# One core, attention and feed-forward layer: the work of attention batch 0 in another order, and no matmuls on a constant tile in batches 2 and 3

### What does this kernel compute?

```python
def reference(...):
    w = L0_cond_weight[itok_B_3_7]
    h = einsum('bsi,boi->bso', x, w)
    q, k, v = h @ wq.T, h @ wk.T, h @ wv.T          # split into heads
    q = q * cos + rotate_half(q) * sin              # k likewise
    scores = einsum('bhqd,bhkd->bhqk', q, k) / sqrt(16)
    attn = softmax(where(causal, scores, NEG))
    x = x + einsum('bhqk,bhkd->bhqd', attn, v) @ wo.T
    y = einsum('bti,oi->bto', x, W) + b + (x @ A[id]) @ B[id] * 2.0
    g, u = qlinear(y, gate), qlinear(y, up)         # 4-bit weights plus rank 32
    return x + qlinear(silu(g) * u, down)
```

### Which lines change?

- The order of batch 0: ACT does the four `k_masked` first and the q work of pair 1 later; POOL's `rope_sum` and `q_lo` of pair 1 come later; DVE's `rotate(1, 1)` stands behind the maxima of batch 1; TensorE issues two scores ahead of `project(1, 5)`. The banks 0 and 7 of the projections of pair 1 are exchanged.
- The three `keep_warm(2, ...)` calls of batches 2 and 3 are left out, in both halves.
- `project_out(0, 0)` runs in batch 3 ahead of `values(3, 0)`, and `project_out(0, 1)` takes its old place.
- The adapters of sequences 1 and 2 of the first half are loaded in two parts each, and `condition` starts on each part as it lands.
- The low-rank product runs with its sequences, one per column group, in the inner loop.
- For odd batches both shift copies are issued by the sync engine; one `reciprocal` of batch 2 moves behind `attention_lo(1)`.

```diff
--- before.py
+++ after.py
@@ -31,7 +31,7 @@
 D_CHUNKS = (I_TILES + 1) // 2
 W_CHUNKS = I_TILES + D_CHUNKS
 U_CHUNKS = W_CHUNKS - I_TILES % 2
-PROJ_BANK = ((4, 5, 6), (0, 7, 1))
+PROJ_BANK = ((4, 5, 6), (7, 0, 1))
 UNITS = PROJ // 2
 S_BANK = (4, 5, 2)
 ST_BANK = (3, 6, 7)
@@ -228,6 +228,7 @@
         s_mask = sem("s_mask")
         s_warm = sem("s_warm")
         s_w0 = [sem(f"s_w0{n}") for n in range(KB)]
+        s_w12 = [sem(f"s_w12{n}") for n in range(4)]
         s_projhi = sem("s_projhi")
         s_cond = sem("s_cond")
         s_xchi = sem("s_xchi")
@@ -306,6 +307,13 @@
                 a = sp.value_load(ids_sb[0:1, i * NB + b:i * NB + b + 1], min_val=0, max_val=ADAPTERS - 1)
                 sp.dma_start(adapter[b], cond_w[bass.ds(a, 1)].rearrange("a p n -> p (a n)")).then_inc(s_wc[b], 16)
 
+            def load_halves(b):
+                a = sp.value_load(ids_sb[0:1, b:b + 1], min_val=0, max_val=ADAPTERS - 1)
+                for c in range(2):
+                    at = slice(2 * H * c, 2 * H * c + 2 * H)
+                    sp.dma_start(adapter[b][:, at], cond_w[bass.ds(a, 1), :, at].rearrange("a p n -> p (a n)")
+                                 ).then_inc(s_w12[2 * b + c - 2], 16)
+
             def load_x(i, b):
                 sp.dma_start(xres[:, :, S * b:S * b + S], xT[i, :, :, S * b:S * b + S]).then_inc(s_x[b], 16)
 
@@ -319,8 +327,8 @@
                         sp.dma_start(adapter[0][:, H * k:H * k + H],
                                      cond_w[bass.ds(a, 1), :, H * k:H * k + H].rearrange("a p n -> p (a n)")
                                      ).then_inc(s_w0[k], 16)
-                    load_adapter(0, 1)
-                    load_adapter(0, 2)
+                    load_halves(1)
+                    load_halves(2)
                     for k in range(KB):
                         sp.dma_start(raw_proj[:, k, :], proj_w[:, PROJ * P * k:PROJ * P * (k + 1)]).then_inc(s_rawp[k], 16)
                     load_adapter(0, 3)
@@ -360,7 +368,7 @@
 
                 def load_shift(b):
                     sp.wait_ge(s_shift, i * NB + b + 1)
-                    for r in range(2 if b == 1 else 1):
+                    for r in range(2 if b % 2 else 1):
                         row = 64 * r + 3
                         sp.dma_start(f(q4[row:row + 1, :, :, S * b:S * b + S]),
                                      f(shift[8 * r:8 * r + 8, b % 2, :])).then_inc(s_srow[b % 2], 16)
@@ -456,7 +464,7 @@
 
             act.dma_start(xres[:, :, :].rearrange("p k n -> p (k n)"),
                           xT[0].rearrange("p k n -> p (k n)")).then_inc(s_x[0], 16)
-            act.wait_ge(s_wc[1], 16)
+            act.wait_ge(s_w12[1], 16)
             act.dma_start(table[:, :], tables).then_inc(s_const, 16)
             act.dma_start(maskf, masks).then_inc(s_mask, 16)
             act.wait_ge(s_zeros, 1)
@@ -518,9 +526,10 @@
                     nc.scalar.activation(shift[:, b % 2, :].rearrange("p (j h n) -> p h j n", j=2, h=2),
                                          bank[at][0:NH // 2, 0:2 * S].rearrange("p (h j n) -> p h j n", j=2, h=2),
                                          ACT.Copy, scale=-1.0).then_inc(s_shift, 1)
-                    act.wait_ge(s_shift, i * NB + b + 1)
-                    act.dma_start(f(q4[67:68, :, :, S * b:S * b + S]),
-                                  f(shift[8:16, b % 2, :])).then_inc(s_srow[b % 2], 16)
+                    if b % 2 == 0:
+                        act.wait_ge(s_shift, i * NB + b + 1)
+                        act.dma_start(f(q4[67:68, :, :, S * b:S * b + S]),
+                                      f(shift[8:16, b % 2, :])).then_inc(s_srow[b % 2], 16)
 
                 def store_values(h):
                     at = S_BANK[ORDER.index(("vt", h, 0)) % 3]
@@ -582,15 +591,15 @@
                         nc.scalar.activation(exps(i, s), bank[ST_BANK[(8 * b + n) % 3]][:, :], ACT.Exp,
                                              scale=QK_SCALE).then_inc(s_exp, 1)
                         if b == 0 and n == 1:
-                            q_both(1, 1)
-                        elif b == 0 and n == 3:
                             k_masked(1, 0)
                             k_masked(1, 1)
-                            q_both(1, 2)
+                        elif b == 0 and n == 3:
+                            k_masked(1, 2)
+                            k_masked(1, 3)
+                            q_both(1, 1)
                         elif b == 0 and n == 5:
                             v_rows(1)
-                            k_masked(1, 2)
-                            k_masked(1, 3)
+                            q_both(1, 2)
                             q_both(1, 3)
                         elif b == 1 and n == 4:
                             store_shift(2)
@@ -722,15 +731,14 @@
 
                 for b in range(NB):
                     for n in range(NKV):
-                        if b == 0 and n == 2:
+                        if b == 0 and n == 4:
                             rope_sum(1, 1)
                             rope_sum(1, 2)
-                        elif b == 0 and n == 4:
+                        elif b == 0 and n == 6:
                             q_lo(1, 1)
-                        elif b == 0 and n == 6:
-                            q_lo(1, 2)
                             rope_sum(1, 3)
                         elif b == 1 and n == 0:
+                            q_lo(1, 2)
                             q_lo(1, 3)
                         elif b == 2 and n == 0:
                             pool.wait_ge(s_pv, i * (NB - 1) + 1)
@@ -910,7 +918,6 @@
                 sum_k(1)
                 for n in (8, 9):
                     read(n)
-                rotate(1, 1)
 
                 todo = iter([n for n in range(FIRST, len(ORDER)) if ORDER[n][:2] not in SCALAR_READS])
 
@@ -934,6 +941,7 @@
                         reciprocal(b, j)
 
                 read_next(5)
+                rotate(1, 1)
                 rotate(1, 2)
                 read_next(3)
                 read_next(2)
@@ -944,9 +952,9 @@
                 read_next(4)
                 reciprocals(1, (0, 1, 2, 3))
                 normalise(1)
-                reciprocals(2, (0, 1))
+                reciprocals(2, (0,))
                 attention_lo(1)
-                reciprocals(2, (2, 3))
+                reciprocals(2, (1, 2, 3))
                 normalise(2)
                 attention_lo(2)
                 b = NB - 1
@@ -971,7 +979,7 @@
                     resident_lo(2)
                     dve.wait_ge(s_lzero, 1)
                 for b in range(NB):
-                    dve.wait_ge(s_lh, i * NB + b + 1)
+                    dve.wait_ge(s_lh, i * NB + NB)
                     block_b = lorah[32 * b:32 * b + 32, S * b:S * b + S]
                     turned = bank[4][32 * b:32 * b + 32, 0:S]
                     nc.vector.tensor_copy(block_b, turned).then_inc(s_lhhi, 1)
@@ -1078,15 +1086,20 @@
                         return mm(input_out(o // 2, b // 2)[:, o % 2, S * (b % 2):S * (b % 2) + S], w[:, k, P * o:P * o + P],
                                   xres[:, k, tokens], start=(k == 0), stop=(k == KB - 1))
 
-                    if i == 0 and b == 0:
+                    if i == 0 and b < 3:
 
                         for first in range(2):
                             for k in range(KB):
-                                pe.wait_ge(s_w0[k], 16)
+                                if b == 0:
+                                    pe.wait_ge(s_w0[k], 16)
+                                else:
+                                    pe.wait_ge(s_w12[2 * b - 2 + k // 2], 16)
                                 for o in (first, first + 2):
-                                    block(o, k)
+                                    last = block(o, k)
+                                    if b == 1 and first and k == KB - 1:
+                                        last.then_inc(s_cond, 1)
                         return
-                    pe.wait_ge(s_wc[b], i * 16 + 16 if b else 16)
+                    pe.wait_ge(s_wc[b], i * 16 + 16 if b == 3 else 16)
                     for o in range(KB):
                         for k in range(KB):
                             last = block(o, k)
@@ -1251,35 +1264,13 @@
                     scores_turned(8 * b + 2 * p)
                     scores_turned(8 * b + 2 * p + 1)
 
-                def batch(b, after):
-
-                    pair(b, 0)
-                    if b == 0:
-                        project(1, 5)
-                    issue_next(after[0])
-                    if b:
-                        sums(b - 1, 1)
-                    else:
-                        pe.wait_ge(s_cos, (2 * i + 1) * UNITS + 2)
-                    pair(b, 1)
-                    issue_next(after[1])
-                    if b:
-                        values(b - 1, 1)
-                    pair(b, 2)
-                    issue_next(after[2])
-                    if b > 1:
```

(58 more changed lines are left out.)

### Where does the old version spend its time?

The page is one execution under the profiler, slowest core; times in us unless marked ns, Lnnn a source line. Parts: engine busy times, 40 slices in busy tenths (PEclk is TensorE's granted clock), DMA queues, the critical chain, the costliest instruction groups (busy, mean ns, idle before and its releaser), DMA issues.

```text
span 363.4 us, 5609 instructions
## 1 busy us (share of the span) xinstructions
PE 346.1 (95%) x2049; PEld 260.8 (72%) x2049; DVE 231.3 (64%) x358; ACT 169.6 (47%) x321; POOL 151.3 (42%) x167
## 2 busy tenths in 40 slices
PE   7899989899999999999999998889999999999995
PEld 3888833238788888888899985332798888888884
DVE  0166858767775599993431677695643658999524
ACT  0458266666522576663000617666520346777300
POOL 7127876864920033332033617777391003333400
PEclk9999989999999999999999999999999999999999
DMA  7954232470323334335085333333203333334003
GB/s 277 396 240 166 83 119 84 193 243 2 138 93 117 116 124 149 133 123 197 0 251 213 101 119 118 103 118 92 87 0 117 115 115 116 117 118 132 11 1 115
DMA packets 22636, 46.82 MB, mean 129 GB/s; under 512 B 2514, under 2 KB 13906, under 8 KB 21202
## 3 DMA queue, kind: packets, MB, share of 16 engines
q1 hardware_dynamic: 22034, 44.97, 35.7%
q10 hardware_dynamic: 576, 1.51, 1.2%
HBM read 36.37 MB, written 2.10 MB: 106 GB/s over the span
## 4 chain that ended last, share of the span: by engine, by line
PE 72%; POOL 6%; DVE 6%; DMA 5%; ACT 5%; SPq 3%; issue 2%; ACTq 0%; DVEq 0%; POOLq 0%
PE bank L1357 11%; PE bank L1358 11%; PE bank L1056 7%; PE bank L1057 6%; PE bank L1058 6%; PE bank L1388 5%; PE bank L1387 5%; PE bank L1199 3%; PE bank L1078 3%; DMA slots<-in_proj_w_dram 3%; DVE nrm L871 3%; POOL ring L746 3%; PE bank L1362 3%; ACT ring L582 2%; DMA stage<-in_cond_w_dram 2%
## 5 line engine op out<-in xcount | busy, mean ns | idle before, releaser
L1358 PE MATMUL bank<-arena,wf 128*128 128x512 f32 x176 | 69.0, 392 | 0.0
L1357 PE MATMUL bank<-arena,wf 128*128 128x512 f32 x176 | 68.9, 391 | 0.0
L746 POOL TENSOR_SCALAR_AFFINE_SELECT ring<-ring 128x512 f32<-128x512 f32 x64 | 41.0, 666 | 18.8 <-ACT ring L582 18.5
L582 ACT ACTIVATE ring<-bank 128x512 f32<-128x512 f32 x64 | 34.4, 594 | 16.0 <-PE bank L1175 14.3
L625 ACT ACTIVATE wf<-stage 128x512 fp32r<-128x512 int32 x32 | 19.9, 630 | 46.1 <-PE bank L1362 41.5
L769 POOL TENSOR_TENSOR xc<-slots,xc 128x512 fp32r<-128x512 f32 x8 | 11.0, 1373 | 72.2 <-ACT xc L642 72.2
L1357 PEld LDWEIGHTS bank<-arena,wf 128*128 128x128 f32 x176 | 33.0, 188 | 7.4
L1358 PEld LDWEIGHTS bank<-arena,wf 128*128 128x128 f32 x176 | 33.0, 188 | 7.3
L851 DVE TENSOR_REDUCE mx<-bank 128x4 f32<-128x512 f32 (+1 forms) x48 | 30.7, 682 | 10.3 <-PE bank L1149 7.8
L1013 DVE SCALAR_TENSOR_TENSOR slots<-slots 128x512 f32<-128x512 f32 x22 | 34.6, 1574 | 0.8
L871 DVE RECIPROCAL nrm<-bank 128x128 f32<-128x128 f32 x32 | 28.5, 926 | 9.8 <-PE bank L1199 9.8
(11 more groups left out here) (146 smaller groups left out, 824.9 us busy)
## 6 DMA issues: line engine op xcount, KB each, us to landing
stage<-in_gu_q_dram SPq DMA_DIRECT2D x22, 512.0 KB, 3.5
stage<-in_dn_q_dram SPq DMA_DIRECT2D x10, 512.0 KB, 3.3
stage<-in_cond_w_dram SPq DMA_DIRECT2D x4, 1024.0 KB, 9.3
arena<-arena SPq DMA_DIRECT2D x32, 128.0 KB, 2.1
raw<-in_cond_w_dram SPq DMA_DIRECT2D x3, 1024.0 KB, 6.7
arena<-slots SPq DMA_DIRECT2D x16, 128.0 KB, 2.1
stage<-in_c_w_dram SPq DMA_DIRECT2D x2, 1024.0 KB, 5.1
out_dram<-slots SPq DMA_DIRECT2D x8, 256.0 KB, 5.1
```

Of the source, the lines that this page charges most:

```text
L582: nc.scalar.activation(exps(i, s), bank[ST_BANK[(8 * b + n) % 3]][:, :], ACT.Exp, scale=QK_SCALE).then_inc(s_exp, 1)
L746: nc.gpsimd.affine_select(out=p, in_=p, compare_op=ALU.is_ge, fill=0.0, base=0, pattern=[[0, GROUPS], [1, S]], channel_multiplier=-1).then ...
L1357: mm(ps[w][:, :], wt[:, w, k, :], xb[:, 0, k, :], start=(k == 0), stop=False)
L1358: mm(ps[w][:, :], wt[:, w, k, :], xb[:, 1, k, :], start=False, stop=(k == KB - 1))
```

### How fast was the old version?

| what | value |
|---|---|
| time, median of 3 runs | 365.74 us (365.56 to 366.65) |
| time of the profiled execution | 365.47 us |
| its span | 363.4 us |
| busy: PE, DVE, ACT, POOL | 346.1, 231.3, 169.6, 151.3 us |
| batch 0 of the first half: first transposed scores to the end of the last sums | 44.27 to 57.76 us |
| the same in the second half | 219.53 to 233.02 us |
| granted TensorE clock, 50 to 55 us | 0.66 |
| granted TensorE clock, 225 to 230 us | 1.00 |

### What was expected?

Matmuls wait on other engines in each half's attention stage, batch 0 being an interlock of DVE, POOL and ACT. Per half +1.6 - 0.69 - 0.54 - 1.2 = -0.8; twice, -1.7 us: 364.1 us, range 361.0 to 367.3.

### What happened to the run time?

Slower: a run takes 1.6% more time than it did.

The changed kernel takes 371.68 us (370.76 to 372.74, four runs) against 365.71 us for the kernel before beside it: a ratio of 1.016, 95% interval 1.012 to 1.020. It is about 6.0 us slower. The profiled execution took 371.65 us; its span is 369.6 us instead of 363.4.

A forecast was written before the change was run, and what follows sets the result against it.

The forecast's parts named there:

- the gains that were to outweigh it: Per half: shift copy 0.69 us, two constant passes 0.54 us and low-rank instructions 1.2 us saved, against batch 0's +1.6 us.
- Batch 0, +1.6 us a half: Batch 0 of each half: pair 1's later second rotation delays the last pair of exponentials from 54.72 to 56.3 us.
- Batch 3's shift copy, 0.69 us: Attention stage of each half: ACT no longer issues this copy, taking 0.69 us off the chain of waits.
- two constant passes, 0.54 us a half: Attention stage of each half: the two constant passes on the chain of waits go, saving 0.54 us.
- The output projection moved into batch 3, 0 us: Batch 3: the moved projection fills a wait, but POOL's splits then set the pace, so 0 us gained.
- The low-rank product, 1.2 us a half: Its 32 instructions, 2.39 us, should take about 1.2 with four column groups side by side, saving 1.2 us a half.
- The start, 0 us: Kernel start: halved adapter loads change no bytes and the projection weights' landing still sets the start, so 0 us.
- The slower case: Late rotation also holds values passes and next scores; batch 0 costs 3.5 us a half, 367.9 us; chance of slower 0.26.

### Why was the prediction wrong?

It said 364.1 us, in a range of 361.0 to 367.3; the kernel took 371.68. The mechanism that it named for batch 0 was right but for a wait that it left out, and so its size was not; the gains that were to outweigh it mostly did not come; and the start was not zero.

**The main cause is the place of the second rotation of pair 1 on DVE, behind the maxima and the shift of batch 1.** With that one line put back in the changed kernel, it took 365.93 us beside 365.92 for the kernel before: 5.75 us of the loss of 6.0. What else changed about cancels: 1.3 us lost with the loads in parts, 1.56 us gained behind the attention of the second half. The rotation gives two of the rotated q of pair 1. POOL sums them, ACT splits them, and ACT's queue holds the last four exponentials of batch 0 behind that. ACT stood idle for 3.57 us in front of the first split, TensorE had no new exponentials to sum, and batch 0 grew from 13.58 to 16.26 us in the first half and from 13.57 to 16.39 in the second.

**Batch 0, +1.6 us a half: mis-sized; it was +2.7 and +2.8.** The prediction followed the rotation to the end of its rope sums (the additions on POOL) and then added ACT's own work of 4.0 us up to the last exponentials. Timeline of the kernel before, then of the changed kernel, first half:

```profile
53.95 0.42 ACT L494 ACTIVATE arena<-slots 128x256 fp32r<-128x256 f32 x1 [1.16 <-POOL slots L689]
```

```profile
55.82 0.42 ACT L502 ACTIVATE arena<-slots 128x256 fp32r<-128x256 f32 x1 [3.57 <-POOL slots L698]
...
57.24 1.22 POOL L754 TENSOR_SCALAR_AFFINE_SELECT ring<-ring 128x512 f32<-128x512 f32 x2 [0.77 <-ACT ring L591]
...
58.43 0.72 POOL L703 TENSOR_TENSOR slots<-slots,arena 128x256 fp32r<-128x256 f32 x1
...
59.12 0.73 POOL L698 TENSOR_TENSOR slots<-slots 128x256 f32<-128x256 f32 x1
...
59.88 0.42 ACT L502 ACTIVATE arena<-slots 128x256 fp32r<-128x256 f32 x1 [1.19 <-POOL slots L698]
```

The first part held: ACT's first split began 8.37 us after the first transposed scores, and 8.1 had been said. The second left out that POOL, too, works in order: the rope sum for the last q (59.12) stands on POOL behind two masks and a subtraction, and ACT waited another 1.19 us for it. The kernel before had a wait of nearly the same length there, 1.16 us, which its trace shows and the sum did not carry along. ACT's work was 3.6 us instead of 4.0, and the rest began 0.3 late: 1.6 + 0.3 - 0.4 + 1.2 gives 2.7 us.

**Batch 3's shift copy, 0.69 us, and two constant passes, 0.54 us a half: failed.** Of these 1.23 us, 0.3 to 0.4 came. Both pieces did leave the chain of waits. What stands there now is POOL, with two masks, 1.24 us for the low part of batch 0's attention output, and four more masks, 5.3 us in a row. TensorE waits for the last of them with the second sums of batch 2; below, the changed kernel, then the same with six constant passes a half put back:

```profile
78.98 1.06 PE L1212 MATMUL bank<-ring,ones 128*32 128x512 f32 x8 [1.02 <-POOL ring L754]
```

```profile
77.19 1.06 PE L1212 MATMUL bank<-ring,ones 128*32 128x512 f32 x8 [0.36 <-POOL ring L754]
```

Counted from the first reciprocal behind batch 0 of the first half, these sums began after 15.60 us in the kernel before, 15.27 in the changed kernel, and 15.22 with the passes put back, which only shortened TensorE's wait. So POOL sets this point. A piece on the chain is worth at most what the next engine in line is short of it.

**The output projection moved into batch 3, 0 us: missed by 0.4.** From those sums to the first reciprocal of batch 3 TensorE now works without a wait, with two products of the output projection of 1.62 us each where one stood, and the stretch took 9.50 us instead of 9.11 in both halves. So batches 1 to 3 came out as long as before, 24.77 and 24.70 us against 24.71: what was gained ahead of those sums was lost behind them. This is read from the timelines; the move was not tried alone.

**The low-rank product, 1.2 us a half: right in one half.** Its 32 instructions take 1.01 us instead of 2.39, so the saving of 1.38 us was a little better than said. In the second half it shows: from the first reciprocal of batch 3 to the end of the span 1.56 us are gone. In the first half the chain goes past it on other engines. The chain of waits of the changed kernel:

```profile
102.53 1.27 ACT guB L458
103.80 1.17 ACT dnA L460 x3
...
105.00 1.59 DVE guB L791
...
106.76 1.50 DVE dnA L792
...
111.00 0.50 PE bank L1347
```

Only the first half splits the resident weights there, and TensorE waits 0.94 us, up to 111.00, for what DVE does behind that work. From the first reciprocal of batch 3 to this use of the product's result it took 22.83 us before and 22.52 after. The Trainium skill, in "TensorE: Matmul & The Clock Gate", section "Measured speedup vs the span model", gives 2.38 times for three column tiles side by side. This trace shows 2.39 / 1.01, that is 2.4 times, though for four groups, and over an order that had used the groups one after another.

**The start, 0 us: failed.** With the adapters of sequences 1 and 2 loaded in parts and nothing else changed, the kernel before went from 365.54 to 366.81 us, a ratio of 1.0036 (1.0012 to 1.0059). The prediction counted bytes only. From 8 to 14 us the parts moved at 304 GB/s where whole loads moved at 384, and the projection weights, queued behind them, landed at 21.8 us instead of 20.2. The Trainium skill, in "DMA: Bandwidth & Descriptors", section "Measured (HBM→SBUF, 128 partitions, SWDGE, issued from GpSimd)", advises transfers of at least 1 MiB. This trace points the same way with parts of half that size, though here another engine issued them. The changed kernel's profile lost 3.25 us at the start, since TensorE had also waited and then ran from 24 to 28 us at a granted clock of 0.57. For the whole kernel the parts cost 1.3 us in the median, and with whole loads the changed kernel took 370.43 us, 1.25 less: part of what the start loses comes back between the halves.

**The slower case was named, with the right culprit and another path.** The sentence on the other side had a late rotation that holds the values passes and the next scores, at 3.5 us a half and 367.9 us. The values passes did wait 1.70 us for it, but the chain of waits goes by POOL and ACT. The loss a half was smaller, 2.75, but its time still assumed all the gains.

**The constant passes and the clock are not the cause.** With the passes missing the clock in batches 2 and 3 was 1.00; with them back the kernel took 372.36 us. Six such passes inside the wait of batch 0 gave 373.59 us: ACT still waited 3.57 us. The last sums of batch 0 in the changed kernel, first and second half:

```profile
62.57 1.06 PE L1212 MATMUL bank<-ring,ones 128*32 128x512 f32 x8 [0.21 <-POOL ring L754]
```

```profile
239.54 1.06 PE L1212 MATMUL bank<-ring,ones 128*32 128x512 f32 x8
```

Both began 15.12 us after the first transposed scores of their half, which came at 47.45 and 224.42 us, right behind POOL's masks, and between the first split and these masks ACT and POOL waited only for each other. So the low clock ahead of them, 0.50 from 55 to 60 us and 0.59 from 235 to 240, did not set them; the 0.13 us by which the second half's batch 0 is longer came behind them. In another kernel a low clock did go with a longer batch: with the loads in parts alone, batch 0 of the first half took 14.22 us, with TensorE on the chain of waits at 0.59 from 55 to 60 us.

**What stays open.** From batch 3 of the first half to the second half's first scores 1.04 us came back. Before, TensorE waited 0.62 us for the third adapter of the second half; in the changed kernel with the loads of the first half whole it still waited 0.53, and with them in parts it did not. The loads of the second half are issued alike, and why they land in time was not found. Where the low clock falls also differs between executions, and what it costs in each was not separated.

### What carries over to other kernels?

When work of a later stage is woven into an earlier one, the producer's place on its engine counts as much as the consumer's. Follow the moved instruction through every in-order queue to the next thing that the stage needs, and add the waits that each queue already has, not only the busy time. A term read off the chain of waits is an upper bound; look at which engine comes next before it is booked as a gain.

### What did the runs show of the hardware?

- With two loads of 1 MB issued as four of 512 KB, the same bytes on one queue, 304 instead of 384 GB/s moved from 8 to 14 us, and the kernel took 1.3 us longer. From 10 to 14 us all six traces with such parts show 287 to 306 GB/s, and the two with whole loads 391 and 410.
- A product of 32 matmuls of 128 columns in four column groups took 1.01 us with the groups in the inner loop, and 2.39 us with one group after another.
- With six constant passes in the wait of batch 0 the granted clock was 1.00 from 55 to 60 us, but the low stretch came later, 0.66 from 60 to 65 us and 0.52 from 240 to 245, in place of 0.50 from 55 to 60 and 0.59 from 235 to 240 in the changed kernel.
